# Two first-layer blocks a chunk as three products of rounded parts, in a cross-network kernel with a top MLP

## The diff under test

From chunk 4 on (the second tile), the blocks 2 and 4 of the seven of each chunk are no longer one fp32 product. ScalarE rounds the pair product to ph, VectorE makes the rest pl, and TensorE computes k0h·ph + k0l·ph + k0h·pl. The weights of the two blocks are rounded once at the start. In all chunks but the first of the first tile the blocks 2 and 4 are multiplied after slots 20 and 28, seven slots behind their pair products' slots 13 and 21, instead of after 17 and 25. The buffer tmp_z moves into the space of k1raw, and y into u1.

```diff
-MM_LAG = 4
+AT_MM = [9, 13, 20, 21, 28, 29, 33]
+AT_MM_0 = [16, 19, 22, 25, 28, 31, 34]
+SPLIT_BLOCKS = (2, 4)
+SPLIT_RING = 2
+SPLIT_FROM = CHUNKS
+HIGH_AFTER, LOW_AFTER = 2, 3
...
-        tmp_z = sb("tmp_z", [P, TMP_RING, R, H])
+        tmp_z = top[:, (N1 + N2) // P * B:].rearrange("p (i r h) -> p i r h", i=TMP_RING, r=R)
-        y = sb("y", [1, B])
+        y = u1[0:1, :]
...
+            def high_p(c, i):
+
+                n = split_no(c, i)
+                act.wait_ge(s_p1, c * K1B + (BASE + i + 1))
+                if n >= SPLIT_RING:
+                    old_c, old = divmod(n - SPLIT_RING, len(SPLIT_BLOCKS))
+                    act.wait_ge(s_mm1, BASE + (old_c + SPLIT_FROM) * K1B + SPLIT_BLOCKS[old] + 1)
+                nc.scalar.copy(ph[:, n % SPLIT_RING, :], p1[:, (K1B * (c % CHUNKS) + i) % P1_RING, :]).then_inc(s_ph, 1)
...
+                            if t == 0 and k < BLOCKS:
+                                act.wait_ge(s_k1l, 4 + (adds(k) - 1) // 2)
...
+                    for i in SPLIT_BLOCKS if c + 1 >= SPLIT_FROM else ():
+                        if s == pairs_at(t, q)[i] + HIGH_AFTER and not (last and q == CHUNKS - 1):
+                            high_p(c + 1, i)
...
+            act.wait_ge(s_k0w, 1)
+            nc.scalar.copy(k0h[:, :, :], k0w[:, 2:5:2, :]).then_inc(s_k0h, 1)
             act.wait_ge(s_mm1, K1B + BASE)
...
+            def low_p(c, i):
+
+                n = split_no(c, i)
+                dve.wait_ge(s_ph, n + 1)
+                nc.vector.tensor_tensor(pl[:, n % SPLIT_RING, :], p1[:, (K1B * (c % CHUNKS) + i) % P1_RING, :],
+                                        ph[:, n % SPLIT_RING, :].bitcast(F32), ALU.subtract).then_inc(s_pl[n % SPLIT_RING], 1)
...
+                        for i in SPLIT_BLOCKS if c + 1 >= SPLIT_FROM else ():
+                            if s == pairs_at(t, q)[i] + LOW_AFTER:
+                                low_p(c + 1, i)
...
             rest_k1(2)
+            dve.wait_ge(s_k0h, 1)
+            nc.vector.tensor_tensor(k0l[:, :, :], k0w[:, 2:5:2, :], k0h[:, :, :].bitcast(F32),
+                                    ALU.subtract).then_inc(s_k0l, 1)
             all_tiles(tile)
...
-                nc.tensor.matmul(ps[:, ACC1, :], k0w[:, i, :], p1[:, (K1B * q + i) % P1_RING, :],
-                                 start=(i == 0), stop=(i == K1B - 1)).then_inc(s_mm1, 1)
+                if c >= SPLIT_FROM and i in SPLIT_BLOCKS:
+                    n = split_no(c, i)
+                    b = SPLIT_BLOCKS.index(i)
+                    pe.wait_ge(s_k0l, 1)
+                    pe.wait_ge(s_ph, n + 1)
+                    pe.wait_ge(s_pl[n % SPLIT_RING], n // SPLIT_RING + 1)
+                    for w_, x_ in ((k0h, ph), (k0l, ph), (k0h, pl)):
+                        mm = nc.tensor.matmul(ps[:, ACC1, :], w_[:, b, :], x_[:, n % SPLIT_RING, :], start=False, stop=False)
+                else:
+                    mm = nc.tensor.matmul(ps[:, ACC1, :], k0w[:, i, :], p1[:, (K1B * q + i) % P1_RING, :],
+                                          start=(i == 0), stop=(i == K1B - 1))
+                mm.then_inc(s_mm1, 1)
...
-                            if s == pairs_at(t, q)[i] + MM_LAG:
+                            if s == mm_at(t, q)[i]:
                                 layer1(c + 1, nq, i)
```

More of the change, by code:

```diff
@@ L216, in build @@
         top = k1raw[:, :, :].rearrange("p m o -> p (m o)")
+        tmp_z = top[:, (N1 + N2) // P * B:].rearrange("p (i r h) -> p i r h", i=TMP_RING, r=R)
         h1 = top[:, 0:N1 // P * B].rearrange("p (i b) -> p i b", b=B)
         h2 = top[:, N1 // P * B:(N1 + N2) // P * B].rearrange("p (i b) -> p i b", b=B)
-        y = sb("y", [1, B])
+        y = u1[0:1, :]
+        k0h = sb("k0h", [KP, len(SPLIT_BLOCKS), H], F32R)
+        k0l = sb("k0l", [KP, len(SPLIT_BLOCKS), H], F32R)
+        ph = sb("ph", [KP, SPLIT_RING, CH], F32R)
+        pl = sb("pl", [KP, SPLIT_RING, CH], F32R)
         ps = ctx.enter_context(nc.psum_tensor("ps", [P, 8, CH], F32))
@@ L271, in build @@
         s_p1 = sem("s_p1")
+        s_k0h = sem("s_k0h")
+        s_k0l = sem("s_k0l")
+        s_ph = sem("s_ph")
+        s_pl = [sem(f"s_pl{i}") for i in range(SPLIT_RING)]
         s_mm1 = sem("s_mm1")
@@ L287, in misc_count, with split_no, mm_at @@
             return BASE + MISC0 + MISC_ORDER.index((t, q, what, i)) + 1 if t >= 0 else BASE
+        def split_no(c, i):
+            return (c - SPLIT_FROM) * len(SPLIT_BLOCKS) + SPLIT_BLOCKS.index(i)
+        def mm_at(t, q):
+            return AT_MM_0 if t == q == 0 else AT_MM
         def spread_count(t, q):
```

## What the kernel has to compute

```python
# _L0_rec_ref: B, M, D = 512, 40, 16; k0 (128,40,40), k1 and k2 (128,128,40)
x = x0
for k in (k0, k1, k2):
    x = jnp.einsum('bhd,bmd,ohm->bod', x, x0, k)
    outputs.append(jnp.sum(x, axis=-1))
return jnp.concatenate(outputs, axis=1)
...
e = jnp.stack([tbl_0[ids[:, 0]], ..., tbl_39[ids[:, 39]]], axis=1)   # (512, 40, 16)
z = _L0_rec_ref(e, L0_rec_k0, L0_rec_k1, L0_rec_k2)
h = jnp.concatenate([z, dense_ctx], axis=1)
h = jnp.maximum(h @ W_top1 + b_top1, 0.0)
h = jnp.maximum(h @ W_top2 + b_top2, 0.0)
y = h @ W_top3
```

## Baseline

| what | value |
|---|---|
| median of three runs | 684.78 us (683.33 to 684.97) |
| the profiled execution's own time | 685.16 us |
| its span | 681.7 us |
| TensorE matmul (PE) | 666.6 us, 98% of the span |
| VectorE (DVE) | 546.0 us, 80% |
| ScalarE (ACT) | 453.6 us, 67% |
| GpSimd (POOL) | 488.6 us, 72% |
| granted TensorE clock | 1.00 |
| chain that ended last | PE 88%, POOL 8%, issue 2% |
| L831 (first layer) in that chain | 13% of the span |
| L869 (second layer) in that chain | 61% of the span |

### Profiler output for the unedited kernel

One profiled execution on the slowest core, in us unless ns is written; L12 is line 12 of the kernel. 1 busy time (PEld: TensorE's weight loads), 2 busy tenths in 40 slices (PEclk: granted clock), 3 DMA queues, 4 the chain that ended last, 5 costly groups with the idle time before them and its releaser, 6 DMA issues.

```text
span 681.7 us, 11717 instructions
## 1 busy us (share of the span) xinstructions
PE 666.6 (98%) x3232; PEld 485.4 (71%) x3232; DVE 546.0 (80%) x1521; ACT 453.6 (67%) x1447; POOL 488.6 (72%) x427
## 2 busy tenths in 40 slices
PE   4999999999999999999999999999999999999998
PEld 1456767777877777777787777777787777777783
DVE  3688899889579898989769898989759998989910
ACT  1565868686377867687466867777557776768812
POOL 6799898878677878878667788868748554656710
PEclk9999999999999999999999999999999999999999
DMA  3423231303014120303012030302103020210000
GB/s 93 165 73 104 70 107 45 98 22 91 4 54 134 54 78 19 93 4 106 7 32 81 11 99 6 105 8 82 31 7 102 4 89 19 78 30 1 1 1 0
DMA packets 35975, 37.64 MB, mean 55 GB/s; under 512 B 17949, under 2 KB 21149, under 8 KB 35910
## 3 DMA queue, kind: packets, MB, share of 16 engines
q1 hardware_dynamic: 30790, 35.58, 16.5%
q0 software_dynamic: 5120, 1.32, 1.9%
HBM read 9.75 MB, written 0.00 MB: 14 GB/s over the span
## 4 chain that ended last, share of the span: by engine, by line
PE 88%; POOL 8%; issue 2%; DVE 0%; ACT 0%; DMA 0%; POOLq 0%; ACTq 0%; DVEq 0%
PE ps L869 61%; PE ps L831 13%; PE ps L846 5%; POOL emb_first L393 5%; PE ps L840 5%; POOL acc L428 2%; PE ps L939 1%; PE ps L973 1%; PE ps L800 1%; POOL emb L399 0%; PE ps L807 0%; PE ps L978 0%; DMA ids_first<-in_ids_first 0%; DVE x2t L694 0%; PE ps L815 0%
## 5 line engine op out<-in xcount | busy, mean ns | idle before, releaser
L428 POOL TENSOR_TENSOR acc<-acc,tmp_z 128x512 f32<-128x512 f32 x256 | 331.2, 1294 | 129.7 <-ACT tmp_z L543 120.3
L543 ACT ACTIVATE tmp_z<-ps,x0t 128x128 f32<-128x128 f32 x1024 | 292.7, 371 | 122.3 <-PE ps L869 121.0
L727 DVE SCALAR_TENSOR_TENSOR acc<-ps,x0t,acc 128x128 f32<-128x128 f32 x1152 | 322.9, 344 | 62.4 <-PE ps L869 60.4
L869 PE MATMUL ps<-k1h,x1h 128*128 128x512 f32 x640 | 306.0, 478 | 1.8 <-issue 1.1
L869 PE MATMUL ps<-k1l,x1h 128*128 128x512 f32 x640 | 253.3, 396 | 0.0
L869 PE MATMUL ps<-k1h,x1l 128*128 128x512 f32 x640 | 252.3, 394 | 0.0
L869 PEld LDWEIGHTS ps<-k1h,x1h 128*128 128x128 f32 x640 | 120.3, 188 | 56.6 <-DVE acc L727 23.7
L869 PEld LDWEIGHTS ps<-k1l,x1h 128*128 128x128 f32 x640 | 120.7, 189 | 40.5 <-issue 16.8
L869 PEld LDWEIGHTS ps<-k1h,x1l 128*128 128x128 f32 x640 | 120.3, 188 | 29.2
L399 POOL DMA_INDIRECT emb<-in_tables,rows_now x120 | 114.8, 956 | 20.2 <-POOL acc L428 7.1
L831 PE MATMUL ps<-p,k0w 120*128 120x512 f32 x224 | 114.0, 592 | 0.2 <-DVE p L665 0.2
(11 more groups left out here) (65 smaller groups left out, 187.6 us busy)
## 6 DMA issues: line engine op xcount, KB each, us to landing
v<-u SPq DMA_DIRECT2D x315, 80.0 KB
k1raw<-in_k SPq DMA_DIRECT2D x5, 512.0 KB, 5.7
k2w<-in_k SPq DMA_DIRECT2D x5, 512.0 KB
diag<-x0t SPq DMA_DIRECT2D x128, 10.0 KB
emb<-in_tables,rows_now POOLq DMA_INDIRECT x120
w<-in_W_top SPq DMA_DIRECT2D x1, 768.0 KB, 4.6
emb_first<-in_tables,rows_first POOLq DMA_INDIRECT x40, 3.0
consts<-in_consts SPq DMA_DIRECT2D x1, 564.0 KB, 4.8
```

Of the source, the lines that this page charges most:

```text
L428: nc.gpsimd.tensor_tensor(acc[:, n % 2, ACC:, :], acc[:, n % 2, ACC:, :], tmp_z[:, (adds(k) - 1) % TMP_RING, :, :], ALU.add).then_inc(s_ad ...
L543: last_ = nc.scalar.activation(out[:, r, :], ps[:, k % BLK_BANKS, r * H:(r + 1) * H], ACT.Copy, scale=x0t[:, q % 2, n, m:m + 1])
L727: nc.vector.scalar_tensor_tensor(out=out, in0=src, scalar=factor, in1=out, op0=ALU.mult, op1=ALU.add).then_inc(s_y4, 1)
L869: mm = nc.tensor.matmul(ps[:, k % BLK_BANKS, :], x_[:, q % 2, cols], w_[:, R * b:R * (b + 1), :].rearrange("p m o -> p (m o)"), start=(i = ...
```

## Timing with the edit

Run time stayed within half a per cent, down by 0.25%.

The changed kernel takes 682.22 us in the median of 12 runs (681.96 to 683.04), the kernel before 683.91 us in 12 runs beside it (683.30 to 684.97). The ratio is 0.9975, with a 95% interval from 0.9967 to 0.9983: 1.7 us less, where 0.9955 (about 3.1 us less) was forecast. The profiled execution took 682.05 us, with a span of 679.9 us.

The account below looks back on a forecast made before the run. TensorE was taken to bound the kernel where the change acts. From 684.8 us, less 3.8 us on TensorE, plus 0.4 us for stalls and 0.3 us for the weights' rest: 681.7 us (ratio 0.9955), range 679.9 to 684.6 us.

Parts of the forecast that it names:

- within 0.3%: Outcome band for the whole kernel: time within 0.3% of the kernel before, given a chance of 0.21.
- faster by over 0.3%: Outcome band for the whole kernel: more than 0.3% faster than the kernel before, given a chance of 0.70.
- TensorE bounds the kernel, and what leaves it shortens the run one for one.: Waits from 300 to 345 us: TensorE alone, no gap; work leaving it saves one for one unless another engine becomes late.
- 24 x (0.86 - 0.70) = 3.8 us.: On TensorE, two blocks in 12 of 16 chunks: three rounded products replace one fp32 product, 3.8 us less.
- 16 us of new subtractions on VectorE mostly fit into its pauses.: 24 subtractions of 0.68 us on VectorE, 80% busy; one fills its 0.64 us pause in slots 14 to 18 almost exactly.
- The feared way to the other side: VectorE late after each subtraction, four-bank ring runs dry, TensorE pauses 8.2 us: 689.5 us; slower by over 0.3% had chance 0.09.
- Each PSUM bank is free 0.3 us or more before TensorE asks for it, and the new places of the products give VectorE time back.: Stepping TensorE and VectorE on: banks free 0.3 us early; products after slots 20, 28 return VectorE's time before slots 22, 30.
- I allow 0.4 us in all for stalls.: Allowance over the whole run for stalls, 0.4 us added to the forecast time.
- 0.3 us at the start for the rest of the weights.: VectorE's new rest of the weights, ahead of its first evictions: 0.3 us added, estimated as half of 0.68 us.

## Review

### Why the prediction was right in kind and too large in size

The main cause of the measured 1.7 us (ratio 0.9975, 0.9967 to 0.9983) is that TensorE, which bounds this kernel, does 24 first-layer blocks in three products of rounded parts, 0.70 us, instead of one full fp32 product, 0.86 us. That is worth 3.8 us. By the starts of the second-layer blocks, set beside those of the kernel before, 2.5 us of it are given back: 1.4 us where a subtraction of VectorE now meets an add of GpSimd, 0.9 us in the first tile, where the products only changed their places, and 0.2 us at the start. With the first two of these taken away (GpSimd's add cut short, the first tile's products four slots behind their pair products again) the kernel took 680.29 us against 683.90, a ratio of 0.9945 (0.9931 to 0.9958).

That the forecast 681.7 us came within 0.5 us of the measured 682.22 is in part luck: the sum started from 684.8 us, the median of three runs, and that of twelve is 683.91. As a saving, 3.1 us were forecast and 1.7 measured. The outcome, 0.25% faster, lies in the band "within 0.3%", which was given a chance of 0.21 against 0.70 for "faster by over 0.3%".

- *TensorE bounds the kernel, and what leaves it shortens the run one for one.* Held. The new kernel gains 0.15 to 0.17 us on the one before at each of the 24 blocks, and no general lateness of VectorE takes it back.
- *24 x (0.86 - 0.70) = 3.8 us.* Held: 0.70 and 0.86 us stand in the chain after as well, and the 24 steps sum to 3.8 us.
- *16 us of new subtractions on VectorE mostly fit into its pauses.* Held, and in the stretch of the trace that was read (300 to 345 us) there was indeed no pause of TensorE. With 22 of the 24 subtractions left out the kernel took 681.03 us, and TensorE's block starts differ from the changed kernel's in five pauses of 0.28 us alone. The feared way to the other side, half of each subtraction on TensorE (8.2 us), did not come.
- *Each PSUM bank is free 0.3 us or more before TensorE asks for it, and the new places of the products give VectorE time back.* This did not come out even in the stretch that was read: at slot 28 the bank is free 0.06 us before TensorE starts on it, 0.87 us before the change, and leaving the new subtractions out does not change it. At that place it cost TensorE next to nothing.
- *"I allow 0.4 us in all for stalls."* This is the term that failed: it was 2.3 us. It was stepped through in one stretch of one kind of chunk, with each operation's length kept as it was, and two things lay outside that.
  - In five chunks VectorE also makes the rest of the gathered embeddings, a subtraction of two SBUF tensors, just before an eviction that TensorE needs four slots later. Before the change it started 0.45 us ahead of an add of GpSimd and took 0.73 us. The products' new places bring it up to the add, and the new subtraction ahead of it (0.68 us) pushes it 0.25 us behind the add's start, and then it takes 1.53 us and ends 0.5 us after the add; TensorE waits 0.28 us. With GpSimd's add cut to 8 of 128 columns a field, and VectorE's work unchanged, the subtraction took 0.69 us, all five pauses were gone, and the kernel took 681.28 us against 683.90 (0.9961). The bank was then free 0.72 us before its use (1.49 us before the change), and the 0.8 us of the meeting are more than that. Moving the subtraction two slots ahead did not help (682.46 us, 0.9982): there it met the add before, took 1.16 us, and the same pause appeared two slots earlier.
  - So a pause takes both, the meeting and the new subtraction's load. The load without the meeting makes none, as the cut add shows. The meeting without the load makes none either: in a chunk of the first tile, where VectorE has no new subtraction, the embeddings' subtraction took 1.62 us and TensorE did not wait for it. With that tile's products back in their old places it took 0.71 us.
  - The new places of the products hold for the first tile too, where no block is split and nothing is saved. There GpSimd gathers and adds, VectorE is late behind it, and the fp32 product used to fill TensorE's wait for a bank. Put four slots behind again, in the first tile alone, the kernel took 681.43 us (0.9967), and the two losses of 0.45 us were gone from its trace. The prediction looked at the new places only where it expected them to give VectorE time back.
- *0.3 us at the start for the rest of the weights.* Of the right size: VectorE takes 0.42 us for it, ahead of its first evictions, and TensorE's wait for a bank at the seventh block grows from 0.23 to 0.41 us.

What remains open: no run splits the blocks and leaves their products in the old places, so what the new places cost or gave in the other three tiles is not measured by itself. The intervals of the single edits' times overlap; it is their traces that tell them apart.

The Trainium skill, in "SBUF — State Buffer", section "Who interferes with whom", states the rule behind the meeting: a VectorE instruction with two SBUF inputs contends with a GpSimd instruction that reads SBUF, and the pair of ports that they share is an exclusive lock. This case's traces agree: the subtraction takes 1.53 us while an add runs, 0.69 us when there is none. By that rule the new subtractions, which read two SBUF tensors, also hold up GpSimd, and the trace agrees: two adds of 1.3 us each take 3.34 us together where a new subtraction meets them. Which of the two waits is not always told by the starts in the profile: GpSimd waited where its add is shown up to 0.09 us ahead, VectorE where the add is 0.16 or 0.25 us ahead.

### What to carry to other kernels

When an operation is added to an engine off the critical path, step through every kind of stretch it is added to, the ones with rare side work first, and ask which operations behind it will now overlap another engine's that they used to miss; their lengths are then not those of the trace before. Moving an operation of the bounding engine shifts the others against each other in the same way, even where nothing is added. Where such an operation stands in front of a wait, it costs less than its length, so moving it away saves little there and costs again where it lands: change places only where the change pays.

### What the runs showed of the hardware that was not expected

- A subtraction of VectorE on two SBUF tensors (128x320) that started 0.25 us after an add of GpSimd took 1.53 us instead of 0.73, and 1.62 us where it started 0.16 us after it; where it started 0.45 us ahead of the add it took 0.73 us, and the add 1.37 us instead of 1.30.
- Where both started nearly together, GpSimd paid, even though its add is shown a little earlier: by 0.03 us in the kernel with the new subtractions left out (the add took 1.84 us, the embeddings' subtraction 0.72). In the changed kernel the add at 217.84 us is shown 0.08 us ahead of VectorE's new subtraction, which took its usual 0.68 us, and this add and the next took 0.7 us more than twice 1.3 us.
- A gather of GpSimd (an indirect DMA) that started 0.47 us into a new subtraction of VectorE took 1.23 us instead of 0.96; with 22 of the 24 subtractions left out, those gathers took 0.96 us again.
- Full fp32 and rounded products follow each other on TensorE without a price of their own: 0.86 us and 0.70 us a block in any order, and six rounded ones behind an fp32 one 1.40 us.
